# Earlier key and value projections of a cross attention, and its loads issued from another queue

### What does this kernel compute?

```python
x = x + self_attention(layernorm(x))      # 1 head of 128; scores from cos and sin of the angles of Q and K
x = x + cross_attention(layernorm(x), y)  # 16 heads of 16, then a feed-forward with relu
x = x + mixture(layernorm(x))             # 8 experts, each token takes the best one

# self attention
theta_q = Q / w + phase;  theta_k = K / w + phase
sim = cos(theta_q) @ cos(theta_k).T + sin(theta_q) @ sin(theta_k).T
out = (softmax(sim / sqrt(128)) @ V) @ Wo + bo
# cross attention
q = x @ Wq + bq;  k = y @ Wk + bk;  v = y @ Wv + bv
out = relu(concat_heads(softmax(q k.T / 4) v) @ W1 + b1) @ W2 + b2
```

### Which lines change?

It moves 11 of the loads' issues between the queues of ACT and SP (ACT keeps three), brings the context yT in as SP's second load, and gives the columns a semaphore of their own. Key blocks 0 to 2 of the cross attention go around the turning of chunk 0, blocks 3 to 5 behind the first scores of unit 0, blocks 6 and 7 behind pair 4; the values go behind the scores of pairs 5, 6 and 7 (4, 4 and 5 tiles), each before the next pair. ACT empties them in the same order, and takes the first half of chunk 0's sines ahead of the copies of chunk 1. POOL adds bo to the rows between the low parts instead of after them, and DVE takes the scale of the keys after pair 5 instead of after the total.

```diff
...
 LEAD_UNITS = 2
+VALUES_AT = ((0, 4), (4, 8), (8, MT))
...
         SIDE, O_CROSS, O_SELF = (4, 5, 7), 6, 7
-        y_banks = (5, 6, 4)
+        key_banks, value_banks = (0, 1, 2, 4, 5, 4, 5, 4), (6, 5, 4)
...
             xv = a["x"].rearrange("b (t p) n -> p (b t) n", p=P)
-            for q in range(NQ):
+            def x_rows_in(q):
                 sp.dma_start(res[:, q * TPC:(q + 1) * TPC, :], xv[:, q * TPC:(q + 1) * TPC, :]).then_inc(ld_x[q], 16)
-                if q == 0:
-                    sp.dma_start(wqkv, a["wqkv"].rearrange("w (c p) n -> p w c n", c=KD)).then_inc(ld_wqkv, 16)
...
+            x_rows_in(0)
+            sp.dma_start(yT, a["yT"].rearrange("(c p) m -> p c m", c=2)).then_inc(ld_y, 16)
+            x_rows_in(1)
+            sp.dma_start(wv_x, a["xwv"].rearrange("(c p) n -> p c n", c=2)).then_inc(ld_y, 16)
+            for q in range(2, NQ):
+                x_rows_in(q)
+            sp.dma_start(bo_b, a["bo"].partition_broadcast(P)).then_inc(ld_small, 16)
+            sp.dma_start(rows[:, :], a["rows"].partition_broadcast(P)).then_inc(ld_small, 16)
+            sp.dma_start(b1c[:, :], a["b1"]).then_inc(ld_small, 16)
+            sp.dma_start(wo_s, a["wo"]).then_inc(ld_ws, 16)
+            sp.dma_start(wq_x, a["xwq"].rearrange("(c p) n -> p c n", c=KD)).then_inc(ld_ws, 16)
+            sp.dma_start(wr[:, :, :], a["wr"].rearrange("(c p) n -> p c n", c=KD)).then_inc(ld_ws, 16)
+            sp.dma_start(w1_x[:, :, :], a["xw1"].rearrange("(c p) n -> p c n", c=KD)).then_inc(ld_ws, 16)
+            sp.dma_start(w2_x, a["xw2"].rearrange("(c p) n -> p c n", c=NF1)).then_inc(ld_ws, 16)
...
-            for q in range(NQ):
-                low_parts(q)
-            pool.wait_ge(ld_small, 64)
-            for q in range(NQ):
-                add_bo(q)
+            low_parts(0)
+            pool.wait_ge(ld_small, 48)
+            add_bo(0)
+            add_bo(1)
+            low_parts(1)
+            add_bo(2)
+            add_bo(3)
+            low_parts(2)
+            low_parts(3)
...
                 pe.wait_ge(xn_ok, q + 1)
+                if q == 1:
+                    pe.wait_ge(k_evac, 2)
+                elif q == 2:
+                    pe.wait_ge(k_evac, 5)
                 if q >= 2:
...
                 pe.wait_ge(xT_ok, 2 * q + 2)
+                if q in (1, 2):
+                    pe.wait_ge(k_evac, 3 * q)
                 for w in range(2):
...
                     pe.wait_ge(ld_y, 48)
+                elif i == 3:
+                    pe.wait_ge(th_ok, 2)
+                elif i == 5:
+                    pe.wait_ge(k_evac, 4)
+                elif i == 6:
                     pe.wait_ge(th_ok, 2 * NQ)
-                    pe.wait_ge(v_ok, NQ)
-                if i >= 3:
-                    pe.wait_ge(k_evac, i - 2)
                 for y in range(2):
-                    mm = pe.matmul(bank(y_banks[i % 3], mn), wk_x[:, y, c * P:c * P + P], yT[:, y, m0:m0 + mn], start=(y == 0), stop=(y == 1))
+                    mm = pe.matmul(bank(key_banks[i], mn), wk_x[:, y, c * P:c * P + P], yT[:, y, m0:m0 + mn], start=(y == 0), stop=(y == 1))
                 mm.then_inc(k_proj, 1)
...
                 if t == 0:
-                    pe.wait_ge(k_evac, 2 * len(KCH))
-                if t >= 3:
+                    pe.wait_ge(v_ok, NQ)
+                elif t < 3:
+                    pe.wait_ge(k_evac, 6 + t)
+                else:
                     pe.wait_ge(v_evac, t - 2)
                 for y in range(2):
-                    mm = pe.matmul(bank(y_banks[t % 3], D, n), yT[:, y, t * P:t * P + n], wv_x[:, y, :], start=(y == 0), stop=(y == 1))
+                    mm = pe.matmul(bank(value_banks[t % 3], D, n), yT[:, y, t * P:t * P + n], wv_x[:, y, :], start=(y == 0), stop=(y == 1))
                 mm.then_inc(v_proj, 1)
...
             pe.wait_ge(consts, 4)
+            cross_keys(0)
+            cross_keys(1)
+            turn_x(0)
+            cross_keys(2)
             pe.wait_ge(ld_wqkv, 16)
-            for q in range(2):
-                turn_x(q)
-                qkv(q)
+            qkv(0)
+            turn_x(1)
+            qkv(1)
             pe.wait_ge(xT_ok, 4)
...
                 if i == 0:
+                    for j in (3, 4, 5):
+                        cross_keys(j)
                     turn_x(2)
-                if i == 3:
-                    self_values(O_SELF, 0, 2).then_inc(s_pv, 1)
-                    qkv(3)
                 elif i:
...
                     turn_x(3)
+                if i == 3:
+                    qkv(3)
+                if i == 4:
+                    cross_keys(6)
+                    cross_keys(7)
                 if i >= 5:
-                    cross_keys(2 * (i - 5))
-                    cross_keys(2 * (i - 5) + 1)
-            cross_keys(6)
-            cross_keys(7)
-            for t in range(MT):
-                cross_values(t)
+                    for t in range(*VALUES_AT[i - 5]):
+                        cross_values(t)
             pe.wait_ge(v_evac, MT)
...
         def _(act):
-            act.dma_start(cols[:, :], a["cols"]).then_inc(ld_small, 16)
-            act.dma_start(rows[:, :], a["rows"].partition_broadcast(P)).then_inc(ld_small, 16)
-            act.dma_start(bo_b, a["bo"].partition_broadcast(P)).then_inc(ld_small, 16)
-            act.dma_start(b1c[:, :], a["b1"]).then_inc(ld_small, 16)
-            act.dma_start(yT, a["yT"].rearrange("(c p) m -> p c m", c=2)).then_inc(ld_y, 16)
+            act.dma_start(wqkv, a["wqkv"].rearrange("w (c p) n -> p w c n", c=KD)).then_inc(ld_wqkv, 16)
+            act.dma_start(cols[:, :], a["cols"]).then_inc(ld_cols, 16)
             act.dma_start(wk_x, a["xwk"].rearrange("(c p) n -> p c n", c=2)).then_inc(ld_y, 16)
-            act.dma_start(wv_x, a["xwv"].rearrange("(c p) n -> p c n", c=2)).then_inc(ld_y, 16)
-            act.dma_start(wo_s, a["wo"]).then_inc(ld_ws, 16)
-            act.dma_start(wq_x, a["xwq"].rearrange("(c p) n -> p c n", c=KD)).then_inc(ld_ws, 16)
-            act.dma_start(w1_x[:, :, :], a["xw1"].rearrange("(c p) n -> p c n", c=KD)).then_inc(ld_ws, 16)
-            act.dma_start(w2_x, a["xw2"].rearrange("(c p) n -> p c n", c=NF1)).then_inc(ld_ws, 16)
-            act.dma_start(wr[:, :, :], a["wr"].rearrange("(c p) n -> p c n", c=KD)).then_inc(ld_ws, 16)
...
             def cross_key(i):
...
                 act.wait_ge(k_proj, i + 1)
-                act.activation(kf[:, c, m0:m0 + mn], psum[:, y_banks[i % 3], 0:mn], ACT.Identity, bias=cols[:, XBK + c:XBK + c + 1],
+                act.activation(kf[:, c, m0:m0 + mn], psum[:, key_banks[i], 0:mn], ACT.Identity, bias=cols[:, XBK + c:XBK + c + 1],
                                accum_out=ksum[:, c, i // KD:i // KD + 1]).then_inc(k_evac, 1)
...
-            def sines(q):
+            def sines(q, w):
...
                 chunk, th_q, tn_q = ds(q * QC, QC), th[q % 2], tn[q % 2]
-                for w in range(2):
-                    act.wait_ge(ang_ok, 2 * q + w + 1)
-                    act.activation(tn_q[:, w], th_q[:, w], ACT.Abs).then_inc(abs_ok, 1)
-                    act.activation(sc_hi[w][:, 1, chunk], th_q[:, w], ACT.Sin).then_inc(act_own, 1)
-                    act.wait_ge(abs_ok, 2 * q + w + 1)
-                    act.wait_ge(act_own, 4 * q + 2 * w + 1)
-                    act.activation(th_q[:, w], th_q[:, w], ACT.Sin).then_inc(sc_ok, 1)
-                    act.activation(sc_hi[w][:, 0, chunk], tn_q[:, w], ACT.Sin, bias=half_pi[:, 0:1], scale=-1.0).then_inc(act_own, 1)
-                    act.wait_ge(act_own, 4 * q + 2 * w + 2)
-                    act.activation(tn_q[:, w], tn_q[:, w], ACT.Sin, bias=half_pi[:, 0:1], scale=-1.0).then_inc(sc_ok, 1)
+                act.wait_ge(ang_ok, 2 * q + w + 1)
+                act.activation(tn_q[:, w], th_q[:, w], ACT.Abs).then_inc(abs_ok, 1)
+                act.activation(sc_hi[w][:, 1, chunk], th_q[:, w], ACT.Sin).then_inc(act_own, 1)
+                act.wait_ge(abs_ok, 2 * q + w + 1)
+                act.wait_ge(act_own, 4 * q + 2 * w + 1)
+                act.activation(th_q[:, w], th_q[:, w], ACT.Sin).then_inc(sc_ok, 1)
+                act.activation(sc_hi[w][:, 0, chunk], tn_q[:, w], ACT.Sin, bias=half_pi[:, 0:1], scale=-1.0).then_inc(act_own, 1)
+                act.wait_ge(act_own, 4 * q + 2 * w + 2)
+                act.activation(tn_q[:, w], tn_q[:, w], ACT.Sin, bias=half_pi[:, 0:1], scale=-1.0).then_inc(sc_ok, 1)
...
+            def cross_value(t):
+                n = P if t < MT - 1 else MLAST
+                act.wait_ge(v_proj, t + 1)
+                act.copy(vx[0:n, t, :].rearrange("p (h w) -> p h w", w=VW)[:, :, 0:DH],
+                         psum[0:n, value_banks[t % 3], 0:D].rearrange("p (h d) -> p h d", d=DH)).then_inc(v_evac, 1)
...
+            act.wait_ge(ld_cols, 16)
+            cross_key(0)
+            cross_key(1)
             x_turned(0)
+            cross_key(2)
             act.wait_ge(col_ok, 2)
             angles(0)
```

(39 more changed lines are left out.)

### Where does the old version spend its time?

The page is one execution under the profiler, slowest core; times in us unless marked ns, Lnnn a source line. Parts: engine busy times, 40 slices in busy tenths (PEclk is TensorE's granted clock), DMA queues, the critical chain, the costliest instruction groups (busy, mean ns, idle before and its releaser), DMA issues. The chain is left out here.

```text
span 900.1 us, 13149 instructions
## 1 busy us (share of the span) xinstructions
PE 814.4 (90%) x4819; PEld 385.8 (43%) x4845; DVE 303.2 (34%) x808; ACT 560.8 (62%) x816; POOL 116.9 (13%) x91
## 2 busy tenths in 40 slices
PE   1898999799999999999999999997999559999995
PEld 1444654222222222222222211112577449999995
DVE  5855345532112233221252000001336563333332
ACT  1687423388898888888889999995232113333332
POOL 0236450000000000000003000000000023333332
PEclk9998999899999999999999999998999769999999
DMA  9000031914000000400001800001951411111110
GB/s 241 26 1 1 0 107 28 215 61 71 2 1 1 1 1 1 94 1 1 1 1 40 242 1 2 1 1 53 371 185 47 141 47 42 43 56 55 53 48 21
DMA packets 33222, 51.83 MB, mean 58 GB/s; under 512 B 3212, under 2 KB 25872, under 8 KB 33040
## 3 DMA queue, kind: packets, MB, share of 16 engines
q1 hardware_dynamic: 27072, 36.18, 14.9%
q0 software_dynamic: 3408, 11.41, 4.0%
q10 hardware_dynamic: 2688, 3.51, 1.5%
HBM read 37.33 MB, written 14.42 MB: 57 GB/s over the span
## 5 line engine op out<-in xcount | busy, mean ns | idle before, releaser
L1069 ACT ACTIVATE arena<-psum 128x1024 f32<-128x1024 f32 (+1 forms) x416 | 387.3, 1119 | 30.7 <-PE psum L716 30.6
L730 PE MATMUL psum<-arena,vbuf 128*17 128x512 f32 (+1 forms) x1664 | 219.8, 600 | 2.1 <-ACT arena L1069 1.1
L716 PE MATMUL psum<-w1e,arena 64*128 64x512 f16 (+1 forms) x832 | 139.2, 385 | 9.6 <-DMA w1e<-q_parts 1.9
L1140 ACT ACTIVATE pbuf<-psum,duo 128x128 f32<-128x128 f32 x176 | 47.8, 382 | 102.5 <-PE psum L889 102.5
L716 PEld LDWEIGHTS psum<-w1e,arena 64*128 64x128 f16 (+1 forms) x832 | 32.6, 95 | 177.7 <-ACT arena L1069 138.2
L604 PE MATMUL psum<-w1e 128*128 128x512 f16 (+1 forms) x359 | 93.6, 393 | 10.9 <-POOL w1e L455 7.3
L889 PEld LDWEIGHTS psum<-vbuf,duo 128*128 128x128 f32 x704 | 83.1, 194 | 1.0
L889 PE MATMUL psum<-vbuf,duo 128*128 128x128 f32 x704 | 83.4, 277 | 0.0
L899 PE MATMUL psum<-arena,pbuf 128*128 x336 | 76.0, 379 | 0.0
L1368 DVE COPY w1e<-psum 128x512 f32<-128x512 f32 x16 | 11.1, 691 | 177.9 <-PE psum L730 177.9
L604 PEld LDWEIGHTS psum<-w1e 128*128 128x128 f16 (+1 forms) x384 | 35.5, 100 | 78.6 <-issue 37.8
(11 more groups left out here) (206 smaller groups left out, 710.6 us busy)
## 6 DMA issues: line engine op xcount, KB each, us to landing
w1e<-in_w SPq DMA_DIRECT2D x2, 4096.0 KB, 15.9
arena<-in_w SPq DMA_DIRECT2D x8, 1024.0 KB, 12.9
w1e<-q_parts SPq DMA_DIRECT2D x32, 128.0 KB, 4.8
arena<-k_parts SPq DMA_DIRECT2D x32, 100.1 KB, 7.8
res<-in_x SPq DMA_DIRECT2D x4, 512.0 KB, 15.3
q_parts<-duo SPq DMA_DIRECT2D x8, 256.0 KB, 2.4
q_whole<-duo SPq DMA_DIRECT2D x4, 512.0 KB, 7.7
x_rows<-pbuf SPq DMA_DIRECT2D x4, 512.0 KB, 3.6
```

Source lines behind the costliest of these rows:

```text
L716: mm = pe.matmul(bank(2 * (i % 3) + e, QC, n), kst[half, HP * g + hf, t * P:t * P + n], qst[c % 2][half, HP * g + hf, :], start=True, stop ...
L730: mm = pe.matmul(psum[32 * h:32 * h + VW, O_CROSS, :], vx[0:n, t, hh * VW:(hh + 1) * VW], p_x[(2 * k + h // 2) % 6][0:n, (h % 2) * QC:(h % ...
L1069: act.activation(p_x[i % 6][0:n, :], psum[0:n, 2 * (i % 3):2 * (i % 3) + 2, :].rearrange("p b n -> p (b n)"), ACT.Exp, scale=SCORE).then_i ...
L1140: ins = act.activation(hT[j][:, f, :], psum[:, 2 * j + f // 4, (f % 4) * P:(f % 4) * P + P], ACT.Gelu, bias=b1b[j][:, f:f + 1])
```

### What were the times without the change?

| | us |
|---|---|
| time, median of 3 runs (lowest to highest) | 898.59 (897.77 to 901.42) |
| the profiled execution, its own time | 901.88 |
| its span in the trace | 900.1 |
| PE busy | 814.4 (90% of the span) |
| ACT busy | 560.8 (62%) |
| DVE busy | 303.2 (34%) |
| POOL busy | 116.9 (13%) |

### What did the forecast say?

The prediction took PE to bound the kernel; with pair 6 at 91 to 92 us, then pairs 9, values 8 and waits 1 to 2 us, the lead comes 7 us earlier, near 110.5, giving 891.5 us, between 885 and 898.

### Faster or slower?

Run time stayed within half a per cent, down by 0.45%.

| | before | changed |
|---|---|---|
| time, median of 12 runs each (lowest to highest), us | 899.68 (897.31 to 902.5) | 895.43 (894.16 to 898.25) |
| ratio, 95% interval | | 0.9955 (0.9941 to 0.9969) |
| profiled execution, its own time | 901.88 | 895.49 |
| span in the trace | 900.1 | 893.7 |
| start of the lead in the trace | 117.28 | 111.17 |

The kernel became 4.25 us faster, 0.45% by the ratio.

A forecast was written before the change was run, and what follows sets the result against it.

The forecast's parts named there:

- The sum: From pair 6 at 91 to 92 us: two pairs 9, nine values 8, waits 1 to 2; lead near 110.5, 7 us earlier.
- PE bounds the kernel: PE is busy 41 of 46 us before pair 6 and 460 of 484 us in the cross attention behind the lead.
- three key blocks (4 us) move into idle time of PE before chunk 0's projections: Ahead of chunk 0's projections: three blocks, 4 us, go where PE waits 7.2 us because ACT issues loads until 17.8 us.
- chunk 0's projections start 3 us later and finish level: Block 0 waits for 3 MB of loads until about 15 us; projections start some 3 us after 20.36, at a faster clock.
- POOL's adds beside DVE's angles cost 1 to 2 us: Ahead of pair 6: POOL's adding of bo beside DVE's angles may cost 1 to 2 us.
- pair 6 starts near 91 to 92 us, and the lead at 110.5: Pair 6 at about 91 to 92 us after the added costs; the lead at about 110.5 against 117.3 us.
- 3 us for the blocks ahead of pair 2: Key blocks 3 to 5 hold up the turning of chunk 2, and pairs 2 to 6 behind it, by about 3 us.
- 3 for a value that waits for ACT ahead of pair 6: At pair 6: the fourth value waits for ACT, which comes after the sines and an exponential; another 3 us.
- the lead before starts at 117.28 us: Start of the lead in the kernel before, 117.28 us, from which the end should move by as much.
- the spread values pay: First values move ahead of pair 6, where PE idles 2.9 us, then runs 12 matmuls in 5.3 us, elsewhere 2.8.

### Why was the prediction wrong in its sum, and where its credit went?

Main cause: the change gained 4.25 us (899.68 to 895.43) because ACT no longer spends the first 16 to 18 us issuing loads. Its first table load starts at 12.88 instead of 17.94 us with only the issues moved, although the turning of chunk 0 that it follows starts no earlier (11.71 as against 11.22). With the issues moved and no block of keys or values moved, the kernel took 895.27 us against 899.02, a ratio of 0.9964 where the whole change has 0.9955, with overlapping intervals. All the moved blocks, with the adds and the sines' order that came with them, changed the time by no more than the noise: 0.2 us slower by the medians, 0.8 faster by the ratios.

The forecast was 891.5 us, 7.1 us below the 898.59 known then. Its range, 885 to 898, holds the time; the gain was three fifths of the one forecast, and by the ratio (0.45%) just under the 0.5% that it gave a chance of 0.66 to be passed. Two steps failed. The sum took the start of the lead before from one execution that lay above the median, and so came out too large. And the gain was put down to the blocks, where the moved issues alone give it.

- That PE bounds the kernel, and that the end moves as the start of the lead does (the lead is the fixed list of self attention work behind the key and value projections; pairs 0 to 7 are the steps of self attention ahead of it): right. The lead starts 6.1 us earlier between the two first profiles, and from there to the end it takes 782.5 us as against 782.8; in all eight profiles of all kernels this stretch is 782.5 to 783.6 us. The cross attention kept its pace, 451.2 us from its first matmuls to the last by the values as against 452.6, and 451.7 in a second profile of the kernel before.
- That three key blocks (4 us) move into idle time of PE before chunk 0's projections: this step failed. The 7.2 us were idle because ACT was issuing loads. They vanish when the issues go to another queue (projections at 15.3 us with only the loads moved), and then the blocks stand in the way: with them PE begins at 15.00 us, when the last context load has landed, the projections start at 22.85, and pair 0 starts at 41.16 instead of 33.31, 7.85 us later for 4 us of work. With only ACT's order of copies and sines put back it starts at 38.05, so the blocks take 4.7 of the 7.85 and the sines' order 3.1. Measured against the kernel before, the blocks do fit into the idle time, as the next point says; measured against the moved issues, they cost more than their own work. The forecast compared the blocks with the kernel before and never priced the loads' part alone, although the diff holds both.
- That chunk 0's projections start 3 us later and finish level: right, they started 2.5 us later and ended at 28.2 us as against 28.5. But level at chunk 0 is not level at pair 0. The change puts the first sines ahead of ACT's copies of chunk 1, which the forecast did not mention; PE waited 5.04 us and then ran chunk 1's projections in 5.4 instead of 3.7 us, at a granted clock of 0.68, and pair 0 came 2.1 us later than before.
- That POOL's adds beside DVE's angles cost 1 to 2 us: right in cause and about right in size. Put last again, they gave back 1.9 us by the medians (893.49 us) and 1.1 by the ratios (0.9943 against 0.9955, with overlapping intervals). One operation of DVE falls from 2.45 to 0.43 us. The Trainium skill, page "SBUF — State Buffer", section "SBUF: two separate sides", says that the port pair that VectorE and GpSimd share is an exclusive lock, held for a whole instruction, which VectorE needs in a two-port mode or with two SBUF inputs; the trace agrees as far as it goes, the operation took about as long as one of POOL's adds (4.85 us for two).
- That pair 6 starts near 91 to 92 us, and the lead at 110.5: it was 94.16 and 111.17. Ahead of pair 6 the forecast was 2.7 us short, and from pair 6 to the lead it had 19 us where 17.0 were needed; that the lead came so near is in part luck, two errors that cancel. Against the first profile of before, pairs 0, 2, 4 and 6 start 2.1, 4.1, 6.5 and 9.2 us later. The forecast had nothing at pair 0, 3 us for the blocks ahead of pair 2 (2.0 came), 1 to 2 for the adds (2.4 between pairs 2 and 4), and 3 for a value that waits for ACT ahead of pair 6 (2.7 came; that wait itself was 1.2). What it left out is the 2.1 us at pair 0. Yet putting back the sines' order alone left pair 6 at 94.09, putting the adds last alone gave 92.96, and both together 89.23, in an execution of 891.12 us: each hides part of the other.
- That the lead before starts at 117.28 us: a mis-sized term, and the largest in the sum. That profile was of an execution of 901.88 us, 2.2 above the median; a second one, of 899.94 us, had the lead at 114.48. Against that one the changed kernel's lead is 3.3 us earlier and the stretch behind it 1.1 us shorter, together the 4.4 us between the two executions; the medians say 4.25. The forecast measured a stretch in one execution and took it off the median of others: its own 110.5 taken from 114.48 gives 4.0 us. The Trainium skill, page "TensorE: Matmul & The Clock Gate", section "Part 1: The HAM clock gate", says that the number of matmuls at the lower clock varies from run to run of one kernel; the traces agree, pair 6's 12 matmuls took 5.28 us in one execution and 4.44 in another behind the same wait of 2.92 us, at granted clocks of 0.50 and 0.60.
- That the spread values pay: right. With the values put back behind pair 7, and all else as in the change, the kernel took 898.45 us, 3.0 more (ratio to the kernel before 0.9989 against 0.9955). They win back what the early keys, the adds and the sines' order lose.

The books of PE ahead of pair 6 close. Six key blocks and four values more are done there than with the loads alone, 8.1 + 3.5 = 11.6 us at the durations of the trace (1.35 us a block, 0.88 a value). Pair 6 starts 14.9 us later (94.16 against 79.30). The waits of PE up to there, in the changed kernel and then with only the loads moved (engine, line, what it waited for, us in total, times, longest):

```profile
PE psum L612 <- DMA arena<-in_xwv: 15.0, 1, 15.0
PE psum L592 <- ACT duo L982: 5.0, 1, 5.0
PE psum L583 <- DVE w1e L1258: 3.1, 1, 3.1
PE psum L624 <- ACT vbuf L1046: 1.2, 1, 1.2
PE psum L624 <- ACT duo L971: 0.6, 1, 0.6
PE psum L632 <- POOL w1e L469: 0.6, 2, 0.4
```

```profile
PE psum L574 <- DVE w1e L1202: 11.7, 1, 11.7
PE psum L617 <- POOL w1e L468: 4.7, 3, 3.5
PE psum L581 <- ACT duo L963: 2.4, 2, 1.7
PE psum L574 <- DVE w1e L1234: 0.7, 1, 0.7
PE psum L617 <- issue: 0.2, 1, 0.2
```

That is 25.5 us against 19.7, or 22.6 with the 2.92 us just before pair 6, which the second list, cut there, leaves out. The blocks were moved to fill idle time, and idle time grew by 2.9 us: old waits were filled (the 3.5 us at pair 0, the 2.9 us at pair 6), and larger ones made (3.3 us for the context, 5.0 for the copies, 3.1 for DVE). 11.6 + 2.9 are the 14.9 but for 0.4. Behind pair 6 the stretch to the lead is 14.2 us shorter, so the balance is 0.6 us on the wrong side in these two profiles, within what two executions of one kernel differ by.

Left open: whether ACT's copies ahead of the sines are worth something. Alone they gave nothing (895.25 us), together with the adds last the median of 4 runs on another chip was 893.32 us, where the adds alone gave 893.49. The early key blocks were not tried behind chunk 0's projections.

### What carries over to other kernels?

When a change does two things at once, price each against the kernel as the other leaves it: idle time that one part removes can't be filled by the other. An engine that computes should not issue a dozen loads at the start; here twelve issues held ACT for 16.4 to 17.8 us. And a stretch read from one profiled execution is good to no more than the spread between executions, here 2.8 us ahead of the lead in two executions of one kernel, so a gain of that size should be summed from profiles whose time is near the median.

### What did the runs show of the hardware?

The queue of ACT took 4.11 and 4.60 us over the issue of one load of 8 KB, the twelfth in its row, and was done at 16.4 and 17.8 us in two executions of one kernel; SP, with 14 issues in the changed kernel, was done at 16.0 us, with single issues of up to 3.9 us. The Trainium skill, page "DMA: Bandwidth & Descriptors", section "Rules for kernel authors", says that issuing from several engines doesn't add bandwidth and only saves time on the issuing sequencer. The traces agree on the first: with 3.5 of the first 6.0 MB on ACT's queue and 2.5 on SP's the DMA engines were still 75 to 94% busy from 22 to 24 us, and with 5.4 MB on SP's queue and 0.6 on ACT's only 15%. Here the time on ACT's sequencer was worth 3.8 us of the kernel (899.02 to 895.27, with only the issues moved).

A wait of 3.13 us of PE, the same to the hundredth, was followed by eight small matmuls and then 12 larger ones. In the changed kernel they ran at full speed (1.06 and 2.75 us, granted clock 1.00), and with ACT's copies ahead of the sines at the lower of the clock's two levels, 1.2 instead of 2.4 GHz, for nearly all of it (1.94 and 4.86 us, granted clock 0.54). In the 8 us ahead of it PE had waited for 0.36 us in the first and 1.24 us in the second, and no more.
